# Second MoE: first eight weight tiles loaded and split in the second attention; causal mask of the scores' maxima added by VectorE

## The chip, the cores and the metric

The kernel runs on one core of a Trainium2 chip. The metric is the device time of one launch in microseconds (us). Every run has some spread, so times are given as medians with their range. The core's engines work side by side, each through its own list of instructions in order: TensorE (PE; its weight loads are shown as PEld), VectorE (DVE), ScalarE (ACT), GpSimd (POOL) and SyncE (SP), which here only issues transfers. They wait for each other on semaphores.

## What is computed

Two macaron layers over x with 4 batches of 512 tokens and 256 features, 16 heads of 16:

```python
x = x + 0.5 * _L0_ffn_ref(_layernorm(x), ...)
x = x + _L0_attn_ref(_layernorm(x), ...)
x = x + 0.5 * _L0_ffn_ref(_layernorm(x), ...)
x = x + 0.5 * _L1_ffn_ref(_layernorm(x), ...)      # MoE
x = x + _L1_attn_ref(_layernorm(x), ...)
x = x + 0.5 * _L1_ffn_ref(_layernorm(x), ...)      # MoE, the same weights
```

Both attentions are causal, over 512 keys:

```python
scores = jnp.einsum('bhqd,bhkd->bhqk', q, k) * scale
scores = jnp.where(causal, scores, <very negative>)
p = softmax(scores)
```

The MoE has 2 shared and 16 routed experts of width 176. A router picks 4 experts per token by a sigmoid score, and each expert is relu(x @ w1 + b1) @ w2 + b2, weighted with its gate.

## The kernel before, in words

The program is six phases, one after the other: ffn, first attention (about 157 to 396 us of the span), ffn, first MoE (510 to 828), second attention (828 to 1086), second MoE. A phase is one block in which each engine has its own instruction list. A block begins when every engine has ended the one before.

**Precision.** Products are made of three fp32r passes over a high and a low part of each operand (`three_passes`, L211 to L213). So each weight is loaded raw and then split: a rounding copy gives the high part, a subtraction the low part. For the MoE these are `split_hi` (ScalarE, L533) and `split_lo` (VectorE, L538), one pair for each of MT = 25 tiles of 128x512. The raw tile lies where the low part will be. A tile holds 128 hidden rows, first 3 shared tiles, then 22 routed ones, in the order MORDER.

**MoE phase.** For each batch and each tile k: up product into a PSUM bank (6 matmuls), relu (ScalarE, L843), gate multiplication (VectorE, L980; the gates' rows come by DMA through `gates_out`), high part (ScalarE, L856), low part (GpSimd, L891), and four tiles later the down product (L220, L221). In batch 0, before the router's logits (L1011) and scores there are no gates; they are transposed on TensorE (L1018) behind the fourth up product. L1067 adds the experts' second bias near the end of a batch. In the first MoE the tiles are loaded and split during the ffn ahead of it (`split=True`). In the second MoE (`split=False`) loads, splits and constants all begin with the phase: SyncE issues 25 tile loads, ScalarE and VectorE split tile k+3 around tile k, and the up product of tile k waits for its split.

**Attention phase.** The order of every engine comes from one sorted list, `plan`, with a slot and a rank for each event. A slot has one score unit S. Scores are computed twice. First (S, L1542) with queries on partitions, only to find each row's maximum: unit kinds A (query tile 3 of a head pair, 2 x 512 columns), B (query tiles 0 and 2, 2 x 128 and 2 x 384) and C (query tile 1 of both pairs, 4 x 256); five units A, B, A, B, C make one round y of four heads, 16 rounds in a phase. An identity matmul adds the causal mask to the diagonal block of each (L1545, bf16). VectorE takes the negated maxima (L1437) into NM; TensorE waits, before unit i, for the maxima of unit i-2 (two pairs of PSUM banks). NMT (L1553) transposes the maxima of a round, MROW copies them out, and a DMA writes them as one more row of the queries (L1264). Then the scores are computed again with keys on partitions (ST, L1566, with masks by L1570 and L1578), ScalarE takes the exponential (L1365), PV (L1594) multiplies with the values, NORM (L1445 to L1459) divides, and CTX splits the result (ScalarE L1372, GpSimd L1330) for the output product OUT. SyncE also places the queries of each quarter of a batch (PLACE, L1277), GpSimd the keys (L1322).

## Time and profile before

| | us |
|---|---|
| timed runs, median (range), n = 3 | 1421.18 (1417.79 to 1421.78) |
| the profiled execution, its own time | 1416.3 |
| its span, first to last instruction | 1414.5 |

The profile is one execution, so sums are made against its own 1416.3 us; the timed median is 4.9 us above it. The mean granted clock of TensorE over the span is 0.97 of full speed. In the rows below a number in front is the start in us from the span's start, the next one the duration; "x2" means that two instructions are merged into one row; a bracket gives the idle time ahead of an instruction and who ended it.

### The profile page before, as it was taken

The page shows a single profiled execution, that of the slowest core. Times are in us where ns is not written, and L with a number is a line of the kernel's source. Part 1 is how long each engine was busy: PE and PEld are TensorE (multiplying, and loading weights), DVE is VectorE, ACT ScalarE, POOL GpSimd, SP SyncE. Part 2 cuts the span into 40 slices and gives each one's busy share as a digit, 9 for nine tenths or more (in the row PEclk, how much of TensorE's full clock was granted, in tenths as well). Part 3 has the DMA queues.
Part 4 walks back from the last instruction along what each step waited for, and adds up shares of the span by engine and source line. Part 5 has one row for each costly group of instructions (what it writes and reads, how often), then busy time and mean ns, then how long its engine had stood idle before and what let it go on. Part 6 is the DMA issues. An engine that isn't in the chain of part 4 may idle for free. (4 is left out here: it accounts for less than half of the span.)

```text
span 1414.5 us, 20964 instructions
## 1 busy us (share of the span) xinstructions
PE 1326.4 (94%) x7824; PEld 1020.3 (72%) x7824; DVE 788.2 (56%) x1451; ACT 631.8 (45%) x1119; POOL 483.2 (34%) x462
## 2 busy tenths in 40 slices
PE   7999899999979999999999979999996999999998
PEld 5688666666657878788887866666664787878786
DVE  8856577777536734443534368776752673434422
ACT  3443245545524444453444414444543654444443
POOL 0244513423013324354434453122100444444344
PEclk9999899999989999999999999999998899999999
DMA  7200344334040003332222221111102522222223
GB/s 184 55 0 1 58 58 69 59 56 69 2 175 16 1 28 101 112 85 77 67 75 74 92 45 42 35 35 35 35 13 79 188 82 69 85 66 83 68 87 107
DMA packets 57301, 94.40 MB, mean 67 GB/s; under 512 B 13584, under 2 KB 18320, under 8 KB 57008
## 3 DMA queue, kind: packets, MB, share of 16 engines
q1 hardware_dynamic: 51216, 83.86, 21.3%
q0 software_dynamic: 5120, 8.92, 4.1%
q8 instruction: 62, 1.02, 0.3%
q10 hardware_dynamic: 864, 0.28, 0.1%
q14 instruction: 39, 0.32, 0.1%
HBM read 70.14 MB, written 2.36 MB: 51 GB/s over the span
## 5 line engine op out<-in xcount | busy, mean ns | idle before, releaser
L891 POOL TENSOR_TENSOR HLM<-HFM,HHM 128x512 fp32r<-128x512 f32 x176 | 236.4, 1345 | 270.4 <-ACT HHM L856 269.3
L980 DVE TENSOR_TENSOR HFM<-HR,GB 128x512 f32<-128x512 f32 x176 | 138.8, 792 | 323.8 <-ACT HR L843 166.4
L220 PE MATMUL PS<-W,HHM 128*128 128x512 f32 (+1 forms) x800 | 296.5, 404 | 8.2 <-POOL HLM L891 8.2
L1365 ACT ACTIVATE PT<-PS 128x512 f32<-128x512 f32 (+1 forms) x352 | 177.6, 557 | 183.5 <-PE PS L1578 141.9
L221 PE MATMUL PS<-W,HLM 128*128 128x256 f32 (+1 forms) x800 | 225.3, 282 | 0.0
L1437 DVE TENSOR_REDUCE NM<-PS 128x2 f32<-128x1024 f32 (+3 forms) x224 | 196.4, 911 | 43.8 <-PE PS L1545 42.6
L843 ACT ACTIVATE HR<-PS,B 128x512 f32<-128x512 f32 (+1 forms) x200 | 137.6, 688 | 152.0 <-PE PS L213 151.2
L220 PEld LDWEIGHTS PS<-W,HHM 128*128 128x128 f32 (+1 forms) x800 | 151.3, 189 | 53.9 <-POOL HLM L891 17.0
L211 PE MATMUL PS<-XH,W 128*128 128x512 f32 (+1 forms) x400 | 163.2, 408 | 10.4 <-DVE W L538 7.2
L856 ACT ACTIVATE HHM<-HFM 128x512 fp32r<-128x512 f32 x176 | 111.2, 632 | 131.2 <-PE PS L221 96.8
L212 PE MATMUL PS<-XH,W 128*128 128x512 f32 (+1 forms) x400 | 162.0, 405 | 0.0
L213 PE MATMUL PS<-XL,W 128*128 128x512 f32 (+1 forms) x400 | 161.9, 405 | 0.0
L221 PEld LDWEIGHTS PS<-W,HLM 128*128 128x128 f32 (+1 forms) x800 | 152.1, 190 | 5.7
L1542 PE MATMUL PS<-KS,QZ 126*128 126x128 f32 (+3 forms) x512 | 139.8, 366 | 7.6 <-DVE NM L1437 3.6
L1566 PE MATMUL PS<-QZ,KS 128*128 128x512 f32 (+2 forms) x384 | 131.0, 412 | 12.6 <-ACT PT L1365 10.0
L211 PEld LDWEIGHTS PS<-XH,W 128*128 128x128 f32 (+1 forms) x400 | 77.2, 193 | 30.5 <-issue 9.0
L1542 PEld LDWEIGHTS PS<-KS,QZ 126*128 126x128 f32 x512 | 80.5, 197 | 20.7 <-issue 15.8
L213 PEld LDWEIGHTS PS<-XL,W 128*128 128x128 f32 (+1 forms) x400 | 77.0, 192 | 19.6
L728 POOL TENSOR_TENSOR HL<-HF,HH 128x512 fp32r<-128x512 f32 x40 | 53.4, 1335 | 107.1 <-ACT HH L674 107.1
L1566 PEld LDWEIGHTS PS<-QZ,KS 128*128 128x128 f32 x384 | 66.3, 192 | 28.0 <-ACT PT L1365 21.6
L212 PEld LDWEIGHTS PS<-XH,W 128*128 128x128 f32 (+1 forms) x400 | 77.3, 193 | 11.3
L1330 POOL TENSOR_TENSOR CTXL<-TP,CTXH 128x512 fp32r<-128x512 f32 x16 | 20.4, 1276 | 181.3 <-ACT CTXH L1372 166.9
(149 smaller groups left out, 2264.3 us busy)
## 6 DMA issues: line engine op xcount, KB each, us to landing
GB<-gates SPq DMA_DIRECT2D x64, 256.0 KB, 3.2
RAW<-in_m_w SPq DMA_DIRECT2D x50, 256.0 KB, 6.2
QZ<-QKH SPq DMA_DIRECT2D x128, 64.0 KB, 2.3
GB<-gates SPq DMA_DIRECT2D x32, 224.0 KB, 2.9
GB<-gates SPq DMA_DIRECT2D x32, 192.0 KB, 2.7
KS<-QKH POOLq DMA_DIRECT2D x80, 64.0 KB, 3.8
GB<-gates SPq DMA_DIRECT2D x32, 160.0 KB, 2.5
QZ<-QKL SPq DMA_DIRECT2D x64, 64.0 KB, 3.4
```

The lines of the kernel that those rows point to most:

```text
L211: pe.matmul(psum, w_hi, x_hi, start=start, stop=False)
L212: pe.matmul(psum, w_lo, x_hi, start=False, stop=False)
L213: return pe.matmul(psum, w_hi, x_lo, start=False, stop=stop)
L220: pe.matmul(PS[:, 4 + j, :].rearrange("p (a n) -> p a n", a=2), h_hi[:, tok], w, start=first, stop=False)
L221: mm = pe.matmul(PS[:, 4 + j, 0:D], h_lo[:, tok], w[:, 0, :], start=False, stop=stop)
L843: act.activation(HR[0:w, k % HRN, :], PS[0:w, 1 + k % BANKS, :], ACT.Relu, bias=B1[0:w, m:m + 1]).then_inc(ms["relu"], 1)
L891: pool.tensor_tensor(HL[0:w, k % 2, :], h_tile(k), HH[0:w, k % 2, :].bitcast(F32), ALU.subtract).then_inc(ms["hl"], 1)
L980: dve.tensor_tensor(HF[:, k % 2, :], HR[:, k % HRN, :], GB[:, n % NG, :], ALU.mult).then_inc(ms["h"], 1)
L1365: act.activation(PT[:, m % RING, 0:w], PS[:, st_bank(m), 0:w], ACT.Exp, scale=0.25).then_inc(A["exp"], 1)
L1437: dve.tensor_reduce(dst, src, AX.X, ALU.max, negate=True).then_inc(A["smax"], 1)
L1542: pe.matmul(PS[:, b0 + h, c0:c0 + n], QZ[0:MAXROW, z, qt * P:(qt + 1) * P], KS[0:MAXROW, kidx(a, z), 0:n], start=True, stop=False)
L1566: pe.matmul(dst, KS[:, kidx(a, z), kt * P:(kt + 1) * P], QZ[:, z + heads[0]:z + heads[-1] + 1, kt * P:SEQ], start=True, stop=False)
```

## The change

The causal mask for the maxima is no longer added by TensorE. VectorE's reduction becomes, for each head and query tile, one instruction that adds a mask tile from SBUF to the scores in place in PSUM and takes the minimum of their negatives, with one result per partition. A round has 16 such instructions in place of 7 reductions. The mask tile is widened from 128 to 512 columns (zeros, then the triangle). This holds for both attentions.

The second MoE's weight object is made before the second attention. SyncE loads tiles 0 to 7 and the constants in that attention, ahead of the queries of batch 1, quarter 0; GpSimd splits one tile after the transposed maxima of each of the rounds 5 to 12; ScalarE and VectorE split the constants in rounds 9 and 10. The other 17 tiles are loaded when the second MoE starts, and split three tiles ahead as before. The tiles lie in memory in reverse order, so that the early ones don't overlap the attention's buffers; the groups of loads that share a semaphore are cut differently, and the area for software DMA descriptors is set to 8192 bytes.

On TensorE, one round in the first attention, before (units A and B, then the transposed maxima of the round ahead):

```order
L1542 MATMUL PS<-KS,QZ 128x512 x2
L1545 MATMUL PS<-MKB,IDB 128x128 x2
L1542 MATMUL PS<-KS,QZ 128x128 x2
L1545 MATMUL PS<-MKB,IDB 128x128 x2
L1542 MATMUL PS<-KS,QZ 128x384 x2
L1545 MATMUL PS<-MKB,IDB 128x128 x2
L1553 MATMUL PS<-IDENT,NM 4x128 x4
```

and the same place with the change, with the next unit A behind it:

```order
L1557 MATMUL PS<-KS,QZ 128x512 x2
L1557 MATMUL PS<-KS,QZ 128x128 x2
L1557 MATMUL PS<-KS,QZ 128x384 x2
L1566 MATMUL PS<-IDENT,NM 4x128 x4
L1557 MATMUL PS<-KS,QZ 128x512 x2
```

The three pairs of mask matmuls (MKB) are gone and nothing has taken their place.

On VectorE, early in the first attention, before (a unit C, then units A and B with B's two parts, and the queries' low parts between units):

```order
L1437 TENSOR_REDUCE NM<-PS 128x2x2
L1437 TENSOR_REDUCE NM<-PS 128x2 x4
L1388 SCALAR_TENSOR_TENSOR QKL<-PS,BQK,QKH 128x512
L1437 TENSOR_REDUCE NM<-PS 128x2 x2
L1388 SCALAR_TENSOR_TENSOR QKL<-PS,BQK,QKH 128x512
```

and with the change a unit A and the first part of a unit B; "ISA" is the add-and-minimum, and the row with NM alone writes its result:

```order
L1448 ISA PS,NM<-PS,MKB 128x512
L1448 ISA NM 128x1
L1448 ISA PS,NM<-PS,MKB 128x512
L1448 ISA NM 128x1
L1448 ISA PS,NM<-PS,MKB 128x128
L1448 ISA NM 128x1
L1448 ISA PS,NM<-PS,MKB 128x128
L1448 ISA NM 128x1
```

One instruction for two heads has become four: two for each head.

On SyncE, in the second attention, before (two rows of maxima, the queries of batch 1, quarter 0, the next row of maxima):

```order
L1264 DMA QZ<-MROW 1x4x512 x2
L1277 DMA QZ<-QKH 16x2x512 x2
L1277 DMA QZ<-QKL 16x2x512
L1277 DMA QZ<-QKH 16x2x512 x2
L1277 DMA QZ<-QKL 16x2x512
L1264 DMA QZ<-MROW 1x4x512
```

and with the change:

```order
L1268 DMA QZ<-MROW 1x4x512 x2
L543 DMA RAW_9801<-in_m_w 128x512 x8
L538 DMA CR<-in_m_centroids 128x32
L538 DMA B_5<-in_m_b 128x25
L538 DMA B2R<-in_m_b 128x256
L539 DMA RB<-in_L_ffn_bias 128x16
L1284 DMA QZ<-QKH 16x2x512 x2
L1284 DMA QZ<-QKL 16x2x512
L1284 DMA QZ<-QKH 16x2x512 x2
L1284 DMA QZ<-QKL 16x2x512
L1268 DMA QZ<-MROW 1x4x512
```

Twelve issues now stand between the second row of maxima and the queries.

The diff, cut to its core (a line that is only "..." marks what is left out):

```diff
 PAD = -1.0e30
-RAW_GROUPS = (1, 1, 2, 3, 4, 6, 8)
+RAW_GROUPS = (1, 1, 2, 4, 4, 5, 8)
...
     c["c_maskT"] = c["c_mask"].T.copy()
+    c["c_mask"] = np.concatenate([np.zeros((P, SEQ - P), np.float32), c["c_mask"]], 1)
...
                 self.idb = sb(ctx, f"IDB_{phase}", [P, P], BF16)
-                self.mkb = sb(ctx, f"MKB_{phase}", [P, P], BF16)
+                self.mkb = sb(ctx, f"MKB_{phase}", [P, SEQ], BF16)
...
-            def __init__(self, ctx, phase, occ):
-                self.occ = occ
-                shape = [P, MT, 2, DH * P + D]
-                self.raw = ctx.enter_context(nc.sbuf_tensor(f"RAW_{phase}", shape, F32, side="right"))
-                self.w = nc.alloc_sbuf_tensor_at(f"W_{phase}", shape, F32R, offset=nc.sbuf_top)
+            def __init__(self, ctx, phase, occ, ready):
+                self.occ, self.ready = occ, ready
+                self.ctx, self.phase = ctx, phase
...
+                tile = 2 * (DH * P + D)
+                offset = nc.sbuf_top - 4 * tile * MT
+                self.w = nc.alloc_sbuf_tensor_at(f"W_{phase}", [P, MT, 2, DH * P + D], F32R, offset=offset)
+                self.raw = nc.alloc_sbuf_tensor_at(f"RAW_{phase}", [P, MT, 2, DH * P + D], F32, offset=offset)
+                right("EARLY", [P, tile * ready])
+                self.right = right
+            def late_tiles(self):
+                self.right("LATE", [P, 2 * (DH * P + D) * (MT - self.ready)])
+            @staticmethod
+            def slot(k):
+                return MT - 1 - k
...
-            def load_tiles(self, sp):
-                for k in range(MT):
-                    sp.dma_start(self.raw[:, MORDER[k], 1, :], t["m_w"][k]).then_inc(ms[f"raw{raw_group(k)}"], 16)
+            def load_tiles(self, sp, ks):
+                for k in ks:
+                    sp.dma_start(self.raw[:, self.slot(k), 1, :], t["m_w"][k]).then_inc(ms[f"raw{raw_group(k)}"], 16)
             def split_hi(self, act, k):
-                m, n = MORDER[k], raw_group(k)
+                m, n = self.slot(k), raw_group(k)
...
             def split_lo(self, dve, k):
-                m = MORDER[k]
+                m = self.slot(k)
...
                                   ALU.subtract).then_inc(ms["w_lo"], 1)
+            def split_pool(self, pool, k):
+                m, n = self.slot(k), raw_group(k)
+                pool.wait_ge(ms[f"raw{n}"], 16 * RAW_GROUPS[n] * (self.occ + 1))
+                pool.tensor_copy(self.w[:, m, 0, :], self.raw[:, m, 1, :]).then_inc(ms["w_hi"], 1)
+                pool.wait_ge(ms["w_hi"], self.occ * MT + k + 1)
+                pool.tensor_tensor(self.w[:, m, 1, :], self.raw[:, m, 1, :], self.w[:, m, 0, :].bitcast(F32),
+                                   ALU.subtract).then_inc(ms["w_lo"], 1)
...
                     if moe:
-                        moe.load_tiles(sp)
+                        moe.load_tiles(sp, range(MT))
...
                 W, B1, B2, CT, RB = mw.w, mw.b1, mw.b2, mw.ct, mw.rb
+                AHEAD = 3
...
                     for b, par, s, e, g in STEPS:
-                        if b == 0 and not split:
-                            mw.load_tiles(sp)
+                        if b == 0:
+                            mw.load_tiles(sp, range(mw.ready, MT))
...
                 def _(act):
-                    if not split:
-                        mw.load_consts(act)
...
-                        if b == 0 and not split:
-                            mw.split_hi(act, 0)
-                            mw.consts_hi(act, 0)
-                            mw.split_hi(act, 1)
-                            mw.split_hi(act, 2)
-                            mw.consts_hi(act, 1)
                         for k in range(MT):
-                            if b == 0 and k + 3 < MT and not split:
-                                mw.split_hi(act, k + 3)
+                            if b == 0 and mw.ready <= k + AHEAD < MT:
+                                mw.split_hi(act, k + AHEAD)
...
                         dve.memset(dst, v).then_inc(ms["zero"], 1)
-                    if not split:
-                        mw.split_lo(dve, 0)
-                        mw.consts_lo(dve, 0)
-                        mw.consts_lo(dve, 1)
...
                     for b, par, s, e, g in STEPS:
-                        if b == 0 and not split:
-                            mw.split_lo(dve, 1)
-                            mw.split_lo(dve, 2)
-                            best_scores(s)
-                            mw.split_lo(dve, 3)
-                            gate_values(s)
-                            mw.split_lo(dve, 4)
-                            mw.split_lo(dve, 5)
-                        elif b == 0:
+                        if b == 0:
...
                             k = ST + r
-                            if b == 0 and k + 3 < MT and not split:
-                                mw.split_lo(dve, k + 3)
+                            if b == 0 and mw.ready <= k + AHEAD < MT:
+                                mw.split_lo(dve, k + AHEAD)
...
                             if b == 0:
-                                pe.wait_ge(ms["w_lo"], occ * MT + (MT if split else k + 1))
+                                pe.wait_ge(ms["w_lo"], occ * MT + max(k + 1, mw.ready))
...
                                 cols = slice(f * P, f * P + w)
-                                mm = three_passes(pe, PS[0:w, 1 + k % BANKS, :], W[:, m, 0, cols], W[:, m, 1, cols],
+                                mm = three_passes(pe, PS[0:w, 1 + k % BANKS, :], W[:, mw.slot(k), 0, cols], W[:, mw.slot(k), 1, cols],
...
                             pe.wait_ge(ms["hl"], ONE + s * MT + k + 1)
-                            mm = down_product(pe, HH[0:w, k % 2, :], HL[0:w, k % 2, :], W[0:w, m, :, DH * P:],
+                            mm = down_product(pe, HH[0:w, k % 2, :], HL[0:w, k % 2, :], W[0:w, mw.slot(k), :, DH * P:],
...
                 MAXROW = P - 2
-                READS = (1, 2, 1, 2, 1)
+                READS = (2, 4, 2, 4, 4)
...
                                          MROW[:, y % 2, :].bitcast(F32)).then_inc(A[f"row{y % 2}"], 16)
+                        if x == ("PLACE", 1, 0) and moe:
+                            moe.load_tiles(sp, range(moe.ready))
+                            moe.load_consts(sp)
...
                             pool.memset(QZ[:, z:z + 4, :].bitcast(F32), 0.0).then_inc(A["qz_zero"], 1)
+                        if x[0] == "NMT" and moe and 5 <= x[1] < 5 + moe.ready:
+                            moe.split_pool(pool, x[1] - 5)
...
                             ln_hi_one(act, 4 * phase + x[1] + 1, (x[1] + 1) % 2, x[2], bank(("LN_T",) + x[1:]))
+                        if x[0] == "MROW" and moe and x[1] in (9, 10):
+                            moe.consts_hi(act, x[1] - 9)
...
                             dve.wait_ge(A["s"], i + 1)
-                            b0, c0 = 2 * (i % 2), 4 * y
+                            b0 = 2 * (i % 2)
                             if kind == "C":
-                                parts = [(1, slice(c0, c0 + 4), PS[:, b0:b0 + 2, :].rearrange("p h (z n) -> p h z n", z=2))]
+                                parts = ((0, 1, 0), (1, 1, 2 * P))
+                            elif kind == "A":
+                                parts = ((pair, 3, 0),)
                             else:
-                                cols = slice(c0 + 2 * pair, c0 + 2 * pair + 2)
-                                spans = ((3, 0, SEQ),) if kind == "A" else ((0, 0, P), (2, P, SEQ))
-                                parts = [(qt, cols, PS[:, b0:b0 + 2, lo:hi]) for qt, lo, hi in spans]
-                            for qt, cols, src in parts:
-                                dst = NM[:, qt, cols]
-                                if kind == "C":
-                                    dst = dst.rearrange("p (z h) -> p h z", h=2)
-                                dve.tensor_reduce(dst, src, AX.X, ALU.max, negate=True).then_inc(A["smax"], 1)
+                                parts = ((pair, 0, 0), (pair, 2, P))
+                            for pr, qt, c0 in parts:
+                                n = (qt + 1) * P
+                                for h in range(2):
+                                    z, src = 4 * y + 2 * pr + h, PS[:, b0 + h, c0:c0 + n]
+                                    dve.tensor_tensor_reduce(out=src, in0=src, in1=MKB[:, SEQ - n:], scale=-1.0,
+                                                             scalar=-2.0 * PAD, op0=ALU.add, op1=ALU.min,
+                                                             accum_out=NM[:, qt, z:z + 1]).then_inc(A["smax"], 1)
+                        if x[0] == "NORM" and moe and x[1] in (9, 10):
+                            moe.consts_lo(dve, x[1] - 9)
...
                                     z = 4 * y + 2 * pr + h
-                                    pe.matmul(PS[:, b0 + h, c0:c0 + n], QZ[0:MAXROW, z, qt * P:(qt + 1) * P],
-                                              KS[0:MAXROW, kidx(a, z), 0:n], start=True, stop=False)
-                                for h in range(2):
-                                    mm = pe.matmul(PS[:, b0 + h, c0 + n - P:c0 + n], IDB[:], MKB[:], start=False, stop=True)
+                                    mm = pe.matmul(PS[:, b0 + h, c0:c0 + n], QZ[0:MAXROW, z, qt * P:(qt + 1) * P],
+                                                   KS[0:MAXROW, kidx(a, z), 0:n], start=True, stop=True)
...
                     attn_phase(1, True, att)
-                mw = MoeWeights(moe_ctx, 3, 0)
+                mw = MoeWeights(moe_ctx, 3, 0, MT)
...
             att = AttnWeights(att_ctx, 4, False)
-            moe_phase(3, 0, 2 * BATCHES, mw, True, att)
-        attn_phase(4, False, att)
-        att_ctx.close()
+            moe_phase(3, 0, 2 * BATCHES, mw, att)
         with ExitStack() as ctx:
-            moe_phase(5, 1, 3 * BATCHES, MoeWeights(ctx, 5, 1), False)
+            mw = MoeWeights(ctx, 5, 1, 8)
+            attn_phase(4, False, att, mw)
+            att_ctx.close()
+            mw.late_tiles()
+            moe_phase(5, 1, 3 * BATCHES, mw)
...
-    nc = bacc.Bacc("TRN2", target_bir_lowering=False, num_devices=1)
+    nc = bacc.Bacc("TRN2", target_bir_lowering=False, num_devices=1, dynamic_dma_scratch_size=8192)
```

## Rows read from the trace of the kernel before

The rows of a page or an answer stand as they are. Engines' rows in groups 2 and 8 give, after the window's length, busy us and instructions of PE, PEld, DVE, ACT and POOL, then the granted clock of TensorE, the DMA share and GB/s.

**Rows 1.** The page's busy time of each engine, share of the span, instructions.
```profile
PE 1326.4 (94%) x7824; PEld 1020.3 (72%) x7824; DVE 788.2 (56%) x1451; ACT 631.8 (45%) x1119; POOL 483.2 (34%) x462
```

**Rows 2.** Busy time of each engine in the steady part of either attention.
```profile
180.00:360.00 180.00, 173.71 (x1414) 118.62 (x1411) 133.16 (x214) 92.33 (x179) 54.00 (x84) 1.00 0.39 59
850.00:1040.00 190.00, 181.90 (x1427) 122.75 (x1425) 138.74 (x218) 90.75 (x177) 42.20 (x45) 0.99 0.16 36
```

**Rows 3.** VectorE groups by shape in 180 to 360: busy us, mean ns.
```profile
L1437 DVE TENSOR_REDUCE NM<-PS 128x2 f32<-128x1024 f32 x28 | 33.9, 1211 | 1.9 <-PE PS L1545 1.7
...
L1437 DVE TENSOR_REDUCE NM<-PS 128x2 f32<-128x256 f32 x28 | 11.6, 416 | 2.9 <-PE PS L1545 2.8
```

**Rows 4.** Waits in 180 to 360: us in total, times, longest.
```profile
PEld PS L1566 <- ACT PT L1365: 7.6, 18, 0.5
...
PE PS L1542 <- DVE NM L1437: 1.1, 4, 0.5
```

**Rows 5.** TensorE in order of time, second attention: start, us, what.
```profile
933.71 0.73 PE L1542 MATMUL PS<-KS,QZ 126*128 126x512 f32 x2
934.28 0.29 PE L1545 MATMUL PS<-MKB,IDB 128*128 128x128 bf16 x2
934.38 0.48 PE L211 MATMUL PS<-XH,AW 128*128 128x512 f32 x1
934.69 0.39 PE L212 MATMUL PS<-XH,AW 128*128 128x512 f32 x1
934.92 0.40 PE L213 MATMUL PS<-XL,AW 128*128 128x512 f32 x1
```

**Rows 6.** VectorE in order of time, second attention.
```profile
930.87 1.23 DVE L1437 TENSOR_REDUCE NM<-PS 128x4 f32<-128x1024 f32 x1 [1.88 <-PE PS L1545]
932.02 0.15 DVE L157 TENSOR_TENSOR LTMP<-LST 128x4 f32<-128x4 f32 x1
932.09 0.16 DVE L158 TENSOR_TENSOR LTMP<-LST 128x4 f32<-128x4 f32 x1
932.16 0.16 DVE L159 TENSOR_TENSOR LTMP<-LST 128x4 f32<-128x4 f32 x1
932.36 0.16 DVE L161 TENSOR_TENSOR LTMP<-LTMP 128x4 f32<-128x4 f32 x1
...
941.62 1.60 DVE L179 TENSOR_SCALAR XN<-X,LMEAN,LRS 128x256 f32<-128x256 f32 x2
```

**Rows 7.** In order of time, from the attention into the second MoE.
```profile
1084.63 0.28 PE L213 MATMUL PS<-AW,CTXH 128*128 128x256 f32 x1
...
1085.91 13.55 SPq L528 DMA_DIRECT2D RAW<-in_m_w  x25
...
1090.14 0.77 PE L211 MATMUL PS<-XH,W 128*128 128x512 f32 x1 [5.24 <-DVE W L538]
...
1094.35 0.38 PE L1011 MATMUL PS<-CT,XH 128*128 128x16 f32 x1 [1.30 <-DVE CT L551]
...
1106.07 0.60 PE L1018 MATMUL PS<-IDENT,G 128*128 128x128 f32 x4
```

**Rows 8.** 5 us of the second MoE; PEclk is third from last.
```profile
1095.00:1100.00 5.00, 5.00 (x23) 4.97 (x24) 1.70 (x4) 3.54 (x7) 0.00 (x0) 0.50 1.06 392
```

**Rows 9.** TensorE in order of time, start of the first MoE.
```profile
510.72 0.77 PE L211 MATMUL PS<-XH,W 128*128 128x512 f32 x1 [3.19 <-PEq L560]
...
522.15 0.60 PE L1018 MATMUL PS<-IDENT,G 128*128 128x128 f32 x4
```

**Rows 10.** The gate bias product L1067, first batch of either MoE.
```profile
592.90 0.86 PE L1067 MATMUL PS<-B,GT 128*128 128x512 f32 x3
...
1178.89 1.10 PE L1067 MATMUL PS<-B,GT 128*128 128x512 f32 x4
```

**Rows 11.** SyncE's transfers in the second attention.
```profile
888.46 0.59 SPq L1277 DMA_DIRECT2D QZ<-QKL  x1
892.31 0.64 SPq L1264 DMA_DIRECT2D QZ<-MROW  x1
```

4 lines of the change are left out of this document (2 added, 2 removed).

## The prediction

> **What bounds the kernel now.** I read the page first, then a table of engines over the steady part of each attention, then the waits there, then rows in order of time. On the page TensorE is busy for 94% of the span [rows 1]: work taken from it can shorten the kernel, if nothing else is nearly as full. In the steady attention that has to be asked of VectorE. One round is one value of y, four heads of one batch, with five score units (A, B, A, B, C); there are 16 rounds in each attention, 32 in all. A round has two 1024-column reductions of the form 128x2, and the first window shows 28 of them [rows 3], so 14 rounds; the second window holds 14 too. So a round lasts 180/14 = 12.86 us in the first attention and 190/14 = 13.57 us in the second, with TensorE busy for 12.4 and 13.0 us of it, VectorE for 9.51 and 9.91 us [rows 2]. TensorE waited for a maximum only 1.1 us in 180, and its weight loads for an exponential 7.6 us [rows 4]. TensorE is the bound, and VectorE has some 3.5 us a round to spare. The start of the second MoE is bound otherwise: by a load, by two splits and by TensorE's lower clock, below.
>
> **Part 1, the mask matmuls go (both attentions).** Each pair of score matmuls is now followed by a pair of 128-column mask matmuls. The two take 934.38 - 934.28 = 0.10 us. And the fp32r matmul behind them is late: from the start of L211 to that of L212 it takes 934.69 - 934.38 = 0.31 us, from L212 to L213, the same form, 0.23 us [rows 5]. So a pair costs 0.10 us of its own and 0.08 us in what follows, 0.18 us. A round has 8 pairs (one in each A, two in each B and in C): 1.44 us a round, 46 us over 32 rounds. Where the follower loses nothing it is 0.10 x 8 x 32 = 26 us, the lower bound of what TensorE is relieved of. I take 46 us, since the rows show the late follower. TensorE's floor for a round becomes 12.86 - 1.44 = 11.4 us and 13.57 - 1.44 = 12.1 us.
>
> **Part 2, what VectorE gets instead.** A round has 7 reductions now, and 16 add-and-minimum instructions then, each followed by an instruction that writes its one result per partition: 32 for 7. The elements are the same, 5120 per partition. By the durations of the 1024- and 256-column reductions, (1211 - 416)/768 = 1.035 ns an element [rows 3], 5.3 us a round. What an instruction adds to that when another follows is read from starts: the 1024-column reduction at 930.87 has its follower at 932.02, 1.15 us, 0.09 us above its elements; two small independent instructions start 0.07 us apart; one that waits for the result of the one in front starts 0.20 us after it [rows 6]. Now: 5.3 + 7 x 0.08 = 5.9 us. Then, if the readout runs behind its main instruction as independent ones do: 5.3 + 16 x (0.08 + 0.07) = 7.7 us, 1.8 us a round more. If the readout starts as one that waits: 16 x (0.20 + 0.07) gives 9.6 us, 3.8 us more. No row shows an instruction of VectorE with such a readout, nor one that writes PSUM. The nearest row for a slow one is L179, two of 256 columns in 1.60 us [rows 6], 0.8 us each where a 256-column reduction takes 0.42 us [rows 3]: twice the time per element would be 5.3 us more again, 7.1 us in all. A gain on VectorE I exclude, since elements and instructions are both no fewer. I take 1.8 us: the small independent rows are the nearest, as nothing in the listing waits between the two instructions.
>
> The busy times of [rows 2] count the last 0.08 us of an instruction, which a follower would overlap, some five times a round; without it VectorE needs 9.5 - 0.4 + 1.8 = 10.9 us of the 11.4 us, and 11.3 of the 12.1 us. So both engines are about 95% full, and the order of each is fixed: TensorE may run two units ahead of the maxima and no more. Some rounds carry more VectorE work than the mean (rotations, normalisation, transposes), and there TensorE will wait. I let a third of the 1.44 us go back into such waits, also into waits for the exponentials [rows 4]: 0.95 us a round stays, 30 us, less 1 us for the first rounds of the phases, where VectorE is fuller still. Part 1 and 2: -29 us, with 46 as the most.
>
> The Trainium skill (VectorE: DVE Perf Modes, the section on the TRN2 errata) speaks against this edit: a VectorE instruction pays a fixed time whatever its size, so that many small ones cost more than one large; its table has 120 cycles for a PSUM source and 58 for an SBUF one, 0.125 and 0.06 us. Nine more of the one and 16 more of the other would be an estimate of 2.1 us a round by that page in place of 1.8, and the gain some 5 us smaller. The rows above show 0.09 us beyond the elements, less than that page's 0.125.
>
> **Part 3, eight tiles of the second MoE early.** Now the last matmul of the attention starts at 1084.63, the block's loads are issued from 1085.91, and the first expert matmul starts at 1090.14, behind load and split of the first tile [rows 7]. It then runs at the lower of the two clocks, 1.2 GHz (0.50 granted in 1095 to 1100, [rows 8]), also waits for the router's constants, and reaches the transposes of the gates (L1018) at 1106.07: 15.9 us after its start. The first MoE, whose weights lie ready, needs 522.15 - 510.72 = 11.4 us for the same row [rows 9]. With tiles ready the block can start its matmuls about when its first instructions go out, 1086.1. So L1018 would come at 1097.5, 8.6 us earlier. If the clock stays low over the whole stretch, it is some 5 us (4.0 for the start, 1.3 for the router, whose first matmul at 1094.35 had been idle for 1.30 us [rows 7]); if splits no longer hold it later either, 2.0 us more, since from L1018 to L1067 it takes 72.8 us here and 70.75 in the first MoE [rows 9, 10]. I take 8.5 us, with 5 and 10.6 as the bounds. The 17 late tiles are no new stall: 17 issues at 13.55/25 = 0.54 us [rows 7] are out 9.2 us after the start, and tile 8 is wanted only after eight up products.
>
> What this costs where it goes. SyncE issues 12 transfers in the second attention, behind the second row of maxima and ahead of the query rows of batch 1: 12 x 0.54 = 6.5 us. That queue is idle between; the query rows now end at 888.46 + 0.59 and the next row of maxima is at 892.31 [rows 11], 3.3 us of room, and the weights go out mostly in the idle time ahead. Price 0 to 3 us once; I take 0. GpSimd gets 8 casts and 8 subtractions. Its 128x512 operations take about 1.3 us, so some 21 us, where it is busy for 42 of 190 us [rows 2]; it waits for nobody there and TensorE only for its context rows. Taken at 0; if each split made a context row late by its 2.6 us, four of them 10 us. The other edits (tile order in memory, group sizes, a smaller descriptor area, wider mask) move no step that anyone waits for in the rows; 0.
>
> **Sum.** -29 - 8.5 = -37.5 us against the profiled execution: 1416.3 to 1378.8 us. The median of the timed runs is 1421.2 us, above it, so I predict 1383.5 us.
>
> **Rivals.** (a) *The readout waits.* VectorE needs 9.5 - 0.4 + 3.8 = 12.9 and 13.3 us a round, what the rounds last now: TensorE's relief becomes waiting for maxima, the attentions give back 0 to 5 us or cost as much, and the MoE's 8.5 us is most of what is left: about 1415 us. For it: the 0.20 us row. Against it: there is no semaphore between the two. The Trainium skill (VectorE: DVE Perf Modes, Two Vector instructions with no wait between them) says that an accumulator output is two instructions and that one is held until all earlier ones end only when the start partition changes quadrant, which it does not here; it would leave rival (a) out. (b) *VectorE becomes the bound, the other side.* If main instruction and readout don't overlap at all (0.15 + 0.16 us each), it is 4.4 us a round more, rounds of about 13.8 and 14.2 us, +25 us, 1438 us in all; at half the rate of elements, 7.1 us, +103 us, 1516 us. It decides from about 4.1 us a round on; the forecast has 1.8. For it: 9 more instructions that write PSUM, which no row shows. Against: all other rows with one PSUM source cost one rate. (c) *The early tiles bring nothing*, as the first gates or VectorE's queue bind the start anyway: 1392 us. (d) *All of it stays*: -46 - 10.6, 1365 us.
>
> **How the numbers follow.** Forecast 0.55, (a) 0.20, (b) 0.12, (c) 0.05, (d) 0.08. Low end 1366 us, with (d) just at it; high end 1420 us, which takes in (a) and the late context rows and leaves (b) out. A measurement of this kernel can tell about 0.3%, 4.3 us, from no change. Faster by more: 0.55 + 0.05 + 0.08 and half of (a), 0.78; within: 0.09; slower: (b) and a little of (a), 0.13.
>
> **What would show it.** Mask matmuls of the maxima gone and TensorE's rounds near 12 and 12.7 us; readouts of about 0.07 us spacing (0.2: rival (a)); VectorE busy over 85% of the attention windows; waits of score matmuls for maxima up from 1 us to some 5 to 8 us in 14 rounds; the first expert matmul under 2 us after the attention's last; L1018 about 11.5 us later. It is wrong if an add-and-minimum of 512 columns takes over 0.8 us, or if TensorE waits for maxima in every round.

## The result, and the profile after

| | before, us | after, us |
|---|---|---|
| timed runs side by side, median (range), n = 4 each | 1420.06 (1417.79 to 1421.78) | 1396.40 (1393.24 to 1399.66) |
| the profiled execution, its own time | 1416.3 | 1395.3 |
| its span | 1414.5 | 1393.5 |

The ratio is 0.983, with a 95% interval of 0.9815 to 0.9846: 24 us faster, where 37.5 us had been predicted. The changed kernel's time, 1396.4 us, lies in the predicted range (1366 to 1420 us) and 13 us above the predicted value. Between the two profiled executions the gain is 21.0 us.

The page's busy time of each engine, to be read against [rows 1]:

```profile
PE 1298.4 (93%) x7312; PEld 1000.4 (72%) x7312; DVE 817.7 (59%) x2243; ACT 626.8 (45%) x1111; POOL 497.3 (36%) x478
```

TensorE has lost 512 instructions, VectorE has 792 more. The steady attentions, busy time of each engine in two windows with 28 units A (14 rounds by the prediction's count), against [rows 2]:

```profile
180.00:353.00 173.00, 162.97 (x1186) 110.33 (x1187) 148.15 (x552) 91.88 (x179) 54.13 (x84) 0.99 0.40 61
844.00:1026.00 182.00, 169.27 (x1200) 113.47 (x1198) 154.93 (x567) 89.98 (x177) 57.42 (x60) 0.99 0.21 49
```

By that count a round is 12.4 and 13.0 us. But rounds differ in length (10.7 to 14.4 us in the first attention, from the fifth on), and a window with 28 units A does not hold exactly 14 of them. From the first unit A of the second round to that of the sixteenth, the mean round was 13.29 us in the first attention and 14.01 us in the second, and is now 12.93 and 13.48 us: a gain of 0.36 and 0.53 us. So the round lengths in the prediction, 12.86 and 13.57 us, were some 0.4 us short. VectorE's share is 86 and 85%. TensorE's share fell from 97 and 96% to 94 and 93%: it has less work, and it waits more.

VectorE's groups by shape in 180 to 353 (busy us, mean ns), against [rows 3]:

```profile
L1448 DVE CUSTOM_DVE_ANT_0 PS<-PS,MKB 128x512 f32<-128x512 f32 x56 | 37.9, 718 | 1.5 <-PE PS L1557 1.4
L1448 DVE DVE_READ_ACCUMULATOR2_ANT NM<- 128x1 f32 x218 | 30.7, 141 | 0.0
...
L1448 DVE CUSTOM_DVE_ANT_0 PS<-PS,MKB 128x128 f32<-128x128 f32 x56 | 15.4, 316 | 1.1 <-PE PS L1557 1.1
```

and VectorE in order of time in the second attention, against [rows 6]:

```profile
927.06 0.69 DVE L1448 CUSTOM_DVE_ANT_0 PS<-PS,MKB 128x512 f32<-128x512 f32 x1
927.67 0.14 DVE L1448 DVE_READ_ACCUMULATOR2_ANT NM<- 128x1 f32 x1
927.67 0.73 DVE L1448 CUSTOM_DVE_ANT_0 PS<-PS,MKB 128x512 f32<-128x512 f32 x1
928.32 0.14 DVE L1448 DVE_READ_ACCUMULATOR2_ANT NM<- 128x1 f32 x1
...
930.32 0.29 DVE L1448 CUSTOM_DVE_ANT_0 PS<-PS,MKB 128x128 f32<-128x128 f32 x1
930.52 0.14 DVE L1448 DVE_READ_ACCUMULATOR2_ANT NM<- 128x1 f32 x1
930.52 0.33 DVE L1448 CUSTOM_DVE_ANT_0 PS<-PS,MKB 128x128 f32<-128x128 f32 x1
930.77 0.14 DVE L1448 DVE_READ_ACCUMULATOR2_ANT NM<- 128x1 f32 x1
930.77 0.60 DVE L1448 CUSTOM_DVE_ANT_0 PS<-PS,MKB 128x384 f32<-128x384 f32 x1
931.28 0.14 DVE L1448 DVE_READ_ACCUMULATOR2_ANT NM<- 128x1 f32 x1
```

The readout has a record of 0.14 us, but it starts at the same moment as the next main instruction. What counts is the distance of two main instructions. The first of a run has 927.67 - 927.06 = 0.61 us for 512 columns and 930.52 - 930.32 = 0.20 us for 128; one that stands behind another has 930.77 - 930.52 = 0.25 us for 128. Over the whole trace the medians are 0.608, 0.342 and 0.206 us for a first one of 512, 256 and 128 columns, and 0.648, 0.382 and 0.249 us (0.516 us for 384) behind another. Above the elements at 1.035 ns that is 0.08 us alone and 0.12 us behind another: the readout in front costs the next instruction 0.04 us. The prediction had assumed 0.15 us for both together. A round costs VectorE about 5.3 + 16 x 0.11 = 7.1 us instead of 5.9: 1.2 us more, not 1.8.

The Trainium skill (VectorE: DVE Perf Modes, Two Vector instructions with no wait between them) says that the accumulator's readout is an instruction of its own, and that an instruction is held until the earlier ones end when its start quadrant differs from theirs, which it does not here. The trace agrees: the readout at 927.67 starts 0.08 us before the record of its main instruction ends (927.06 + 0.69). The Trainium skill (VectorE: DVE Perf Modes, the section on the TRN2 errata) states a fixed 120 cycles, 0.125 us, for an instruction from PSUM to SBUF; here it is 0.08 us without a readout in front. The estimate of 2.1 us a round that the prediction worked out from that table was too high.

TensorE after a unit of scores, second attention, against [rows 5]:

```profile
926.11 0.39 PE L212 MATMUL PS<-XH,AW 128*128 128x512 f32 x1
926.34 0.39 PE L213 MATMUL PS<-XH,AW 128*128 128x512 f32 x1
926.58 0.39 PE L214 MATMUL PS<-XL,AW 128*128 128x512 f32 x1
```

The first fp32r matmul is no longer late: 926.34 - 926.11 = 0.23 us, where it was 0.31. Waits in the first window, against [rows 4]:

```profile
PEld PS L1579 <- ACT PT L1376: 12.7, 32, 0.6
PEld PS L1557 <- DVE NM L1448: 5.6, 8, 1.5
...
PE PS L1557 <- DVE NM L1448: 3.2, 4, 0.8
```

Score matmuls wait for maxima for 3.2 us (their weight loads for 5.6), instead of 1.1 us. And the weight loads of the second scores now wait for exponentials 32 times and 12.7 us, instead of 18 times and 7.6 us. Last, from the attention into the second MoE, against [rows 7], with the clock in two windows of it, against [rows 8]:

```profile
1071.05 0.28 PE L214 MATMUL PS<-AW,CTXH 128*128 128x256 f32 x1
...
1072.53 0.47 PE L212 MATMUL PS<-XH,W 128*128 128x512 f32 x1 [1.20 <-PEq L1090]
...
1082.40 0.60 PE L1022 MATMUL PS<-IDENT,G 128*128 128x128 f32 x4
...
1156.67 1.08 PE L1071 MATMUL PS<-B,GT 128*128 128x512 f32 x4
```

```profile
1073.00:1078.00 5.00, 5.00 (x33) 4.54 (x33) 0.74 (x7) 2.19 (x3) 0.00 (x0) 0.89 0.94 304
1078.00:1083.00 5.00, 5.00 (x20) 3.71 (x20) 2.55 (x17) 2.29 (x4) 0.51 (x1) 0.77 1.03 378
```

**The ledger.** From the attention's last matmul to the gate bias product of the MoE's first batch it is 1156.67 - 1071.05 = 85.6 us, before 1178.89 - 1084.63 = 94.3 us: 8.6 us gained, against 8.5 predicted. Of the attentions I compare the stretch from the first to the last score unit for the maxima. It is summed here over the starts of all matmuls in it: each one lasts up to the start of the next, so that a wait counts with the matmul ahead of it (both attentions together, us).

| | before | after | difference |
|---|---|---|---|
| masks of the maxima (L1545) | 36.4 | 0 | -36.4 |
| scores for the maxima (L1542, L1557) | 104.4 | 117.8 | +13.4 |
| second scores (L1566, L1579) | 87.6 | 90.7 | +3.2 |
| masks of the second scores | 36.7 | 43.6 | +6.9 |
| all others | 151.9 | 150.7 | -1.2 |
| first to last score unit, both | 416.9 | 402.8 | -14.1 |

So the attentions gave 14 us of the 29 predicted, and the missing 15 us are the whole error against the profiled execution, apart from 1 or 2 us. The table says where: the masks' time is gone, and 23.5 us have come back behind scores and the other masks. Not all of these are new waits: the masks' own distances are 24 us of the 36.4 (see run 7), the other 12 us are mostly waits and late starts that stood behind masks before and now stand behind scores. One step can be read by itself. From a mask of the second scores to the score unit behind it (86 places, where TensorE waits for maxima) it took 4.8 us in all and takes 11.7 us now. The table doesn't say who causes the rest. That is what the runs ask.

### The profile page after: what moved, and what is told of

Its sections match the earlier page's. It is cut to its first block and busy times, and to the rows that moved or that the text cites. A ratio compares the mean times of both kernels' runs of the same rounds, so it can differ in the third digit from the quotient of the medians.

```text
span 1393.5 us, 20739 instructions
## 1 busy us (share of the span) xinstructions
PE 1298.4 (93%) x7312; PEld 1000.4 (72%) x7312; DVE 817.7 (59%) x2243; ACT 626.8 (45%) x1111; POOL 497.3 (36%) x478
## 5 line engine op out<-in xcount | busy, mean ns | idle before, releaser
L1448 DVE CUSTOM_DVE_ANT_0 PS<-PS,MKB 128x128 f32<-128x128 f32 (+3 forms) x512 | 234.0, 522 | 19.1 <-PE PS L1557 18.7
L212 PE MATMUL PS<-XH,W 128*128 128x512 f32 (+1 forms) x400 | 161.3, 403 | 5.5 <-PEq L583 3.2
L213 PE MATMUL PS<-XH,W 128*128 128x512 f32 (+1 forms) x400 | 160.1, 400 | 0.0
L1579 PE MATMUL PS<-QZ,KS 128*128 128x512 f32 (+2 forms) x384 | 134.3, 410 | 15.6 <-ACT PT L1376 10.5
L1557 PE MATMUL PS<-KS,QZ 126*128 126x128 f32 (+3 forms) x512 | 127.3, 363 | 13.0 <-DVE NM L1448 9.7
L1579 PEld LDWEIGHTS PS<-QZ,KS 128*128 128x128 f32 x384 | 68.8, 191 | 45.1 <-ACT PT L1376 35.9
L1557 PEld LDWEIGHTS PS<-KS,QZ 126*128 126x128 f32 x512 | 74.5, 200 | 30.6 <-issue 14.9
L1607 PE MATMUL PS<-PT,V 128*32 128x512 f32 (+3 forms) x1024 | 75.5, 436 | 5.2 <-ACT PT L1376 5.2
```

What stands on the lines that cost most here:

```text
L212: pe.matmul(psum, w_hi, x_hi, start=start, stop=False)
L213: pe.matmul(psum, w_lo, x_hi, start=False, stop=False)
L1448: dve.tensor_tensor_reduce(out=src, in0=src, in1=MKB[:, SEQ - n:], scale=-1.0, scalar=-2.0 * PAD, op0=ALU.add, op1=ALU.min, accum_out=NM[: ...
L1557: mm = pe.matmul(PS[:, b0 + h, c0:c0 + n], QZ[0:MAXROW, z, qt * P:(qt + 1) * P], KS[0:MAXROW, kidx(a, z), 0:n], start=True, stop=True)
L1579: pe.matmul(dst, KS[:, kidx(a, z), kt * P:(kt + 1) * P], QZ[:, z + heads[0]:z + heads[-1] + 1, kt * P:SEQ], start=True, stop=False)
```

## The experiments

Times are medians of runs beside the kernel before on the same chip, whose median was 1419.8 to 1421.8 us in each of these comparisons; "interval" is the 95% interval of the ratio to it. These intervals are 0.003 to 0.006 wide, so a difference of two runs is good to some 4 or 5 us. The stretch from the first to the last score unit, both attentions together, is given as a second measure; it comes from one profiled execution each.

**1 and 2. The two parts alone.** Run e1 puts the masks' part into the kernel before. Run e2 takes the masks' part out of the changed kernel, which is shown here in part:

```diff
-                READS = (2, 4, 2, 4, 4)
+                READS = (1, 2, 1, 2, 1)
...
-                                    dve.tensor_tensor_reduce(out=src, in0=src, in1=MKB[:, SEQ - n:], scale=-1.0,
+                                dve.tensor_reduce(dst, src, AX.X, ALU.max, negate=True).then_inc(A["smax"], 1)
...
+                                for h in range(2):
+                                    mm = pe.matmul(PS[:, b0 + h, c0 + n - P:c0 + n], IDB[:], MKB[:, SEQ - P:], start=False, stop=True)
```

> The kernel before with the masks' part alone (both attentions, wider mask tile, smaller descriptor area), the second MoE as before. Theory A (the two parts add up: the attentions brought 14 us, the MoE 9): 1406 us, both attentions as short as in the changed kernel (197 and 206 us from first to last score unit), 21 us from the second attention's end to the transposes of the gates. Rival B (the early tiles slow the second attention, by their 12 issues on SyncE and 16 operations on GpSimd, so the masks alone would have brought more): second attention 201 us or less, 1401 us.

> The changed kernel with the masks back on TensorE and the reductions of before; early tiles stay. Theory A: attentions of 204 and 213 us as before, the second MoE 9 us shorter, 1411 us. Rival B: second attention 216 us or more, 1414 us or more, since the early tiles disturb it.

Measured: e1 1410.5 us (interval 0.9898 to 0.9953), e2 1411.0 us (0.9902 to 0.9954). First to last score unit: e1 196.7 and 206.8 us, e2 203.0 and 214.7; before 203.7 and 213.2, with the change 197.1 and 205.7. The parts are 10.0 and 9.6 us, 19.6 in sum where both together give 23.7; with some 4 us of uncertainty on each that does not contradict a plain sum. The stretches say it more sharply: e1's attentions are 13.4 us shorter where the change has 14.1, and e2's second MoE reaches its first gate bias product 8.3 us earlier where the change has 8.6. e2 came out as forecast. e1 missed its 1406 us by 4.5: its second MoE takes 96.6 us to that product where the kernel before took 94.3, for a reason that stays open. Rival B falls: without the early tiles the second attention is no shorter (206.8 against 205.7). What the tiles cost where they went is at most the 1.5 us by which e2's second attention is longer than before (214.7 against 213.2), inside the 0 to 3 us of the prediction.

**3 and 4. Is it VectorE?** Run e3 has neither masks on TensorE nor the many instructions on VectorE: it leaves the mask of the maxima out, so its output differs, and its exponentials have a smaller scale. Run e4 has both. With e2 and the changed kernel they make a square.

```diff
 # e3: on the changed kernel
-                READS = (2, 4, 2, 4, 4)
+                READS = (1, 2, 1, 2, 1)
...
-                                    dve.tensor_tensor_reduce(out=src, in0=src, in1=MKB[:, SEQ - n:], scale=-1.0,
+                                dve.tensor_reduce(dst, src, AX.X, ALU.max, negate=True).then_inc(A["smax"], 1)
...
 # e4: on the changed kernel
+                                for h in range(2):
+                                    mm = pe.matmul(PS[:, b0 + h, c0 + n - P:c0 + n], IDB[:], MKB[:, SEQ - P:], start=False, stop=True)
```

> The changed kernel with no mask at all in the maxima: TensorE adds none, VectorE reduces as before (7 reductions a round). The maxima are then not causal and the exponentials' scale is 0.0025, so the output differs. TensorE's list is that of the changed kernel, VectorE's work that of before. Theory A (VectorE's fuller list is what makes TensorE wait): waits of score matmuls for maxima fall from 5.6 us in 14 rounds of the first attention to about 1, attentions some 6 us shorter each, about 1384 us; if the waits for exponentials go as well, 1376 us. Rival B (TensorE's fixed order and the exponentials give the relief back, VectorE has no part): within 3 us of the changed kernel, 1393 to 1399 us.

> The changed kernel with the mask matmuls put back on TensorE as well: the mask is added twice. Prices VectorE's 16 instructions with TensorE as full as before. Theory A (VectorE's growth of 1.3 us a round costs little while TensorE is the bound): e2 plus 2 to 6 us, 1413 to 1417 us. Rival B (VectorE's growth delays maxima whatever TensorE does): e2 plus 15 us or more, 1426 us. In both a mask pair costs TensorE 0.12 to 0.13 us, 31 to 33 us in all, and its return costs clearly less than that, as it falls into waits.

| us | masks on TensorE | none on TensorE | the masks' price |
|---|---|---|---|
| VectorE: 7 reductions a round | e2 1411.0 | e3 1392.1 | 18.9 |
| VectorE: 16 instructions with readout | e4 1415.5 | after 1396.4 | 19.1 |
| VectorE's price | 4.5 | 4.3 | |

By the stretches (e2 417.7, e3 399.9, e4 420.4, the changed kernel 402.8 us) the masks' price is 17.8 and 17.6 us, VectorE's 2.7 and 2.9. e4 came out as its theory A had it. e3's theory A, 1384 us or less, falls: VectorE's larger share costs 3 to 5 us, the same with or without the masks on TensorE. With the VectorE of before the masks are still worth only 18 to 19 us, not the 37 that they cost TensorE (worked out under run 7). In e3 the waits over the whole run are:

```profile
PEld PS L1577 <- ACT PT L1376: 37.0, 90, 1.7
...
PEld PS L1555 <- DVE NM L1448: 9.7, 10, 1.5
```

where the changed kernel has

```profile
PEld PS L1579 <- ACT PT L1376: 35.9, 88, 1.7
PEld PS L1557 <- DVE NM L1448: 14.2, 19, 1.7
```

and the kernel before 21.6 and 4.5 us (its rows read the same way). The waits for maxima shrink, those for exponentials stay as long. These rows count weight loads, which run partly beside the matmul ahead. The matmuls' own waits for exponentials hardly grew, from 10.0 us before to 10.5 us, while those for maxima went from 3.6 to 9.7 us (6.9 us in e3). So the rows alone can't price the two kinds, and the exponentials became the next theory: TensorE writes second scores into two banks in turn; a bank is free when its exponential is done; and the mask matmuls had stood between two uses of a bank.

**5, 6 and 9. Shorter exponentials.** Each exponential is taken over half its columns, the other half of the buffer PT is set to ones once, so the output differs: e5 on the changed kernel, e6 on e3, e9 on e2.

```diff
+                    dve.memset(PT[:], 1.0)
                     dve.memset(V[:, :, :, HD:], 1.0).then_inc(A["zero"], 1)
...
-                            act.activation(PT[:, m % RING, 0:w], PS[:, st_bank(m), 0:w], ACT.Exp,
+                            act.activation(PT[:, m % RING, 0:w // 2], PS[:, st_bank(m), 0:w // 2], ACT.Exp,
```

> The changed kernel with every exponential taken over the first half of its columns (the other half of the buffer is set to ones once, about 4 us at each attention's start on VectorE, off TensorE's path), so the output differs. Theory A (a score bank is reused as soon as its exponential is done, and the mask matmuls had covered that latency; half the relief goes there): the waits of the second score matmuls for exponentials, 12.7 us in 14 rounds of the first attention, nearly vanish, those for maxima stay or grow; 1386 to 1389 us. Rival B (they are where TensorE's slack shows, and the end is set by VectorE's list): waits move over to the maxima, 1393 to 1398 us.

> Both followers made light: no mask in the maxima and the 7 reductions of before (as in the run without masks) and half-width exponentials (scale 0.0025); the output differs. If the two kinds of waits are all that eats the relief, the whole price of the mask matmuls appears against the kernel with early tiles and masks on TensorE (1411 us): 31 us of its own pitch, 1380 us; with a part of the late follower up to 1376. If TensorE loses it elsewhere (first matmuls of a unit late whatever stands ahead): 1386 us or more.

> The control for the two half-exponential runs: masks on TensorE, reductions and early tiles as in the kernel with early tiles alone (1411 us), exponentials over half their columns (output differs). Setting the buffer to ones holds TensorE back at the start of both attentions, by 7 and about 5 us, in all three half-exponential runs alike (1378.7 and 1386.6 us), which had been expected to be hidden. Theory A (with the masks on TensorE the wait for exponentials was mostly covered; their removal exposes it): half exponentials gain about 6 us here and the setting costs 12, 1415 to 1418 us, so the masks' whole price without exponential waits is 36 to 39 us. Rival B (shorter exponentials help as much with the masks in place as without, so they have no part in what happened to the relief): 1400 to 1403 us, the difference to 1378.7 stays near the 19 us seen with full exponentials.

Measured: e5 1386.6 us (interval 0.9728 to 0.9777), e6 1378.7 us (0.9684 to 0.9731), e9 1409.0 us (0.9886 to 0.9924). My note on the first two was wrong in one thing: the setting of the buffer is not hidden, it stands ahead of the first projections on VectorE (here in e5):

```profile
158.92 5.61 DVE L1389 MEMSET PT<- 128x6656 f32 x1 [2.10 <-issue]
```

The first score unit starts at 177.6 us instead of 170.7, and in the second attention a projection waits 6.9 us instead of 2.1. So all three carry 6.9 + 4.8, some 12 us, that are no part of the question, and are compared with each other. That e5 and e6 landed on their forecasts of 1386 to 1389 and 1376 to 1380 us is therefore luck: without the 12 us they gained more than was forecast. First to last score unit, both attentions: e9 408.3 us, e5 385.0, e6 380.2. With short exponentials the masks are worth 1409.0 - 1378.7 = 30.2 us in the timed runs (28.1 in the stretch), with full ones 18.9 (17.8). So exponentials eat a part of the relief, about 11 us. It misses the 36 to 39 us that the theory wanted for all of it: e9's attentions are 9.4 us shorter than e2's, where I had expected 6, since exponentials made TensorE wait with the masks in place too.

One place shows the mechanism by itself. 30 times a pair of second scores with 512 columns stands directly behind a score unit. The median distance from its first to its second matmul, in us:

| | full exponentials | half exponentials |
|---|---|---|
| masks on TensorE | 0.316 (before), 0.318 (e2) | 0.316 (e9) |
| masks left out | 0.376 (e3) | 0.232 (e6) |
| masks on VectorE | 0.375 (after) | 0.234 (e5) |

With short exponentials the 0.08 us behind a mask is won there. With full ones it is lost again, and more, to a bank that is not free yet: in the changed kernel the second matmul's weight load waits for an exponential in 28 of the 30 places, in the kernel before in none. That is 30 x 0.14 = 4 us of the 11. VectorE has no part in it, as the last two rows agree.

**7. What makes a follower late.** In units B and C one more wait, on a value already reached:

```diff
                             for pr, qt, c0 in parts:
                                 n = (qt + 1) * P
+                                if c0 and i >= 2:
+                                    pe.wait_ge(A["smax"], maxima(i - 2))
```

> The changed kernel with one more wait inside units B and C, on the value that their first matmul has waited for already, so it never holds. It asks what makes a matmul's follower late. Theory A (a matmul ahead of which a semaphore was looked at has its weight load exposed; the masks had nothing to do with most of the lateness): from the third to the fourth matmul of unit C 0.20 us instead of 0.12, in B 0.26 or more instead of 0.24; about 1398 to 1403 us. Rival B (a change from bf16 to fp32r matmuls had made it): starts unchanged, 1394 to 1398 us.

Measured: 1400.9 us (interval 0.983 to 0.9876, the changed kernel's is 0.9815 to 0.9846). The median alone would fit theory A, but the intervals overlap, and the profiled execution (1396.2 us) and its stretch (402.6 us against 402.8) are those of the changed kernel. No distance moves: from the third to the fourth matmul of unit C it is 0.12 us as in the changed kernel, in B 0.23. Theory A falls: a wait that is already met makes no follower late. The starts in the kernels before and after tell the rest. Median distance from an fp32r score matmul to its follower, beyond that of the same form where nothing disturbs it (0.229, 0.174, 0.117 and 0.061 us for 512, 384, 256 and 128 columns):

```
what stands ahead of the matmul         before            after
bf16 mask                               0.081 to 0.085    0.082 to 0.085
fp32r score, unit C, third matmul         -               0.002
fp32r score of 128 columns, unit B        -               0.051 to 0.056
```

So the 0.08 us is the price of a bf16 mask ahead, as the prediction had it. But it goes wholly only where an fp32r matmul of 256 columns or more takes the mask's place. In unit B, behind 128-column matmuls, 0.03 of it goes; where a transpose of maxima or of XN follows (46 of the 160 unit ends), nothing does, as that was never late. Counted out: 106 unit ends (8 more stand directly ahead of the next score unit and are left aside) x 0.08 + 64 parts of B x 0.03 + 32 of C x 0.08 = 13 us, and the masks' own 0.095 x 256 = 24 us: an estimate of 37 us of relief, not 46.

**8, 10, 11 and 12. Another order for the second scores.** If the reuse of a bank comes too early, the remedy is order. In the plan the two banks of a slot stand together behind the score unit, and the last bank of a round directly behind them. TensorE in the changed kernel, in order of time, first attention:

```profile
234.14 0.40 PE L1579 MATMUL PS<-QZ,KS 128*128 128x512 f32 x1
234.38 0.28 PE L1583 MATMUL PS<-MTB,IDB 128*128 128x256 bf16 x1
234.42 0.48 PE L1579 MATMUL PS<-QZ,KS 128*128 128x512 f32 x1
234.74 0.28 PE L1583 MATMUL PS<-MTB,IDB 128*128 128x256 bf16 x1
235.35 0.39 PE L1579 MATMUL PS<-QZ,KS 128*128 128x256 f32 x1 [0.32 <-ACT PT L1376]
```

with ScalarE at the same time:

```profile
234.70 1.09 ACT L1376 ACTIVATE PT<-PS 128x512 f32<-128x512 f32 x2 [0.99 <-PE PS L1583]
235.67 0.69 ACT L1351 ACTIVATE QKH<-PS,BQK 128x512 fp32r<-128x512 f32 x1
236.24 0.61 ACT L1376 ACTIVATE PT<-PS 128x512 f32<-128x512 f32 x1
```

The bank written at 234.14 is wanted again at 234.8, but its exponential starts at 234.70. The third matmul waits until 235.35. The same row, with 0.33 us, stands in the kernel before:

```profile
235.98 0.38 PE L1566 MATMUL PS<-QZ,KS 128*128 128x256 f32 x1 [0.33 <-ACT PT L1365]
```

In e8 one bank goes ahead of the score unit and one behind it; e10 also puts the second one ahead of projections, V, output products and transposes; e11 and e12 are e8 and e10 with masks on TensorE and 7 reductions:

```diff
-                GROUPS = ((0, 1), (2, 3), (4, 5), (6, 7), (8, 9), (10,))
+                GROUPS = tuple((n,) for n in range(NB))
...
                     for n in range(len(GROUPS)):
-                        put(NU * y + n + LAG, 4 if n < NU else 0, "ST", y, n)
+                        put(NU * y + n // 2 + LAG, 4 if n % 2 else 0, "ST", y, n)    # e8, e11
+                        put(NU * y + n // 2 + LAG, 2 if n % 2 else 0, "ST", y, n)    # e10, e12
```

> The changed kernel with another order of the second scores: the two banks of a slot no longer stand together behind the score unit for the maxima, but one ahead of it and one behind it, so that each exponential has a unit's time more even cover. The computation is the same. Theory A (reuse of a bank too early is the cost): waits of second score matmuls for exponentials, 12.7 us in 14 rounds, fall below 6; 1388 to 1392 us. Rival B (each mask matmul now stands alone and changes of weights cost what the waits gave, or the waits move to the maxima): 1396 us or more.

> The order with the two banks of a slot apart (1388.1 us), and the second bank moved ahead of the projections, V products, output products and transposes of its slot, directly behind the score unit. If the remaining waits for exponentials (13 us over the run at the matmuls, 12 at the weight loads) come from slots in which the second bank follows such work and the next one comes soon after: 1383 to 1387 us. If not, or if the exponential now meets ScalarE's casts of the projections: 1388 to 1392 us.

> Banks apart, but masks on TensorE and the reductions of before, early tiles as in the changed kernel (1411 us with the old order). Theory A (the masks covered the exponentials, so the new order brings less with them than the 8 us it brought without): 1406 to 1409 us, and the masks then cost 18 to 21 us against 1388.1, more than the 14.6 us they cost with the old order. Rival B (the new order helps either kernel alike, so what it repairs is not what the removal of the masks exposed): 1401 to 1404 us.

> The order of the fastest run (1378.0 us) with masks on TensorE and the reductions of before, early tiles kept. Theory A (an order that spaces the exponentials lets the relief of the masks reach the end, and brings little to a kernel in which the masks cover them): 1408 to 1415 us, so that the masks cost 30 us or more in this order against 14.6 in the old one. Rival B (this order is better by itself by most of its 18 us, with or without mask matmuls): 1393 to 1400 us.

| order of the second scores | masks on TensorE, us | on VectorE, us | the edit's gain |
|---|---|---|---|
| as in the change | e2 1411.0 | after 1396.4 | 14.6 |
| banks apart | e11 1416.1 (0.9937 to 0.9974) | e8 1388.1 (0.9747 to 0.9787) | 28.0 |
| banks apart, second one earlier | e12 1402.6 (0.9858 to 0.9902) | e10 1378.0 (0.9673 to 0.9724) | 24.5 |

The same edit, masks from TensorE to VectorE, is worth 14.6, 28.0 or 24.5 us, by the order of instructions that it doesn't touch. The stretches say the same, 14.9, 28.4 and 25.2 us; the difference of the last two is within the uncertainty. e8 came out as theory A had it. e10 came out 5 us below its better forecast of 1383 to 1387 us. e11 did on the side of theory A, but outside its numbers: the order brings nothing there, it loses about 5 us (the intervals just overlap, the stretch is 5.7 us longer). e12 lies between the two theories: e10's order brings 18.4 us to the changed kernel and 8.5 us to one with masks on TensorE. So it repairs two things, what the masks' removal exposed and something that was there before. The second is the row above: in e10 the bank at the round's end has work ahead of it, and no wait:

```profile
233.65 0.39 PE L214 MATMUL PS<-XL,AW 128*128 128x512 f32 x1
233.88 0.28 PE L1579 MATMUL PS<-QZ,KS 128*128 128x256 f32 x1
234.00 0.28 PE L1583 MATMUL PS<-MTB,IDB 128*128 128x256 bf16 x1
```

Over e10's whole run the waits for exponentials and maxima are

```profile
PEld PS L1557 <- DVE NM L1448: 9.4, 11, 1.7
PEld PS L1579 <- ACT PT L1376: 9.2, 14, 1.9
```

so 35.9 us have become 9.2. (The matmuls' own waits for exponentials are 7.9 us in e10, against 10.5.) In 180 to 353 TensorE and VectorE are busy for

```profile
180.00:353.00 173.00, 167.34 (x1259) 114.28 (x1258) 155.04 (x581) 99.74 (x188) 53.97 (x84) 0.99 0.41 62
```

97 and 90% of the time. e10 computes the same as the changed kernel, beats it by 18 us and the kernel before by 43.8 us (1378.0 against 1421.8).

## Why the prediction was right or wrong

**Direction and range: right, and the mechanism in the main.** None of the rivals came. The number says little by itself: the range was 54 us wide, and rival (c)'s 1392 us is nearer to the measured 1396.4 us than the forecast's 1383.5. (a) and (b) needed a readout of 0.20 us or more; the main instructions start 0.65 us apart with it. (c) fell with the 8.6 us of the MoE, (d) with the waits and with the smaller relief.

**The mis-sized term is the one for the attentions, -29 us; measured -14.** It had two factors, and the runs part them.

- *The relief of TensorE, 1.44 us a round, 46 us in all: about 37 us by the count under run 7.* The 0.10 us of a pair was right (0.095), and so was the cause of the 0.08 us. Wrong was to grant it to all eight pairs of a round because it stands in one of them [rows 5]. I should have asked at each place what comes behind the mask, and what will stand ahead of that afterwards. This is 9 us of TensorE's work, though not 9 us of the end, since a part of it would have been waited away too.
- *"A third goes back into waits": more than half did.* Of 37 us, 23 went back. I had VectorE in mind as the reason. Its growth has a part of 3 to 5 us, by both sides of the square. About 11 us are waits for exponentials, by the half-width runs, and the runs with the banks apart show 10 to 13 us that come back by order alone. These rows stood in the prediction: in the kernel before TensorE's weight loads waited 7.6 us for exponentials and its matmuls 1.1 us for maxima [rows 4]. The larger wait was named in half a sentence and not priced, and the smaller one got a calculation of its own, because the change touches its engine. How the remaining 7 to 9 us divide was not tested; the two kinds of wait can take each other's place. A part is waits for maxima that TensorE meets by being earlier, even where VectorE has its old work: in e3 the 86 steps ahead of a score unit still take 8.4 us, where it was 4.8 us before.

**VectorE's growth: a little too dear, 1.8 against 1.2 us a round,** by the readout, which costs the next instruction 0.04 us where 0.07 had been taken. The waits of score matmuls for maxima grew less than foretold: 3.2 us in 14 rounds, against "5 to 8" (only the weight loads' 5.6 us would lie in that range). VectorE is busy for 85 to 86% of the windows, as said.

**The second MoE: right in sum, 8.6 against 8.5 us, by two errors that cancel; that is luck.** The first expert matmul starts 1.5 us after the attention's last, as said. The gates' transposes come 11.4 us after it, not 12.9: from the first expert matmul they need 1082.40 - 1072.53 = 9.9 us, where the first MoE's 11.4 had been taken. The clock is granted at 0.89 and 0.77 there. It was 0.50 before [rows 8], and in the first MoE of the kernel before, which lent the 11.4 us, it is 0.66 and 0.75 in the two windows of 5 us from 510 us on. From the transposes to L1071 it takes 74.3 us instead of 72.8, which gives 1.5 us back. So the gates don't set when L1071 starts: in e7 and e10 they come 1.3 us earlier still, 10.0 us after the attention, and L1071 starts 86.0 us after it, not earlier than here (85.6). What sets it was not tested.

**SyncE and GpSimd at nothing: right within 1.5 us, by e2.** The twelve issues end in time; the query rows behind them start last at 872.80 and the next row of maxima at 875.93 (its own room was 3.3 us before, [rows 11]):

```profile
872.80 0.59 SPq L1284 DMA_DIRECT2D QZ<-QKL  x1
875.93 0.64 SPq L1268 DMA_DIRECT2D QZ<-MROW  x1
```

## What to carry to other kernels

Here the work taken from the busiest engine was also time between two uses of a buffer. Before it is counted as gain, list every wait that this engine already has, and price the largest first, not the one on the engine that receives the work. And when a relief comes back smaller than counted, look at the order: here the same edit was worth 14.6 us or 28.0 us, and spacing two banks was worth 18 us, where the masks' part of the change brought 15. A price read at one place (a late follower) holds for places with the same neighbours only; count those.

## What the runs showed of the hardware

- An instruction of VectorE that reads and writes PSUM, adds a tile from SBUF and leaves one result per partition runs at the rate of a plain reduction, 1.035 ns an element: 0.61 us from start to start for 512 columns, with a record of 718 ns. Its readout shows 141 ns in the trace, starts together with the next main instruction, and makes that one 0.04 us longer (0.65 us).
- An fp32r matmul's follower comes 0.081 to 0.085 us late where a bf16 matmul stood ahead of it, for all widths from 128 to 512 columns. A semaphore wait that is already met adds nothing to it (run e7).
- Setting 6656 columns of fp32 on VectorE took 5.61 us, and held TensorE back by 6.9 us in the first attention, where it had been taken as hidden.
